# A transformer layer on eight cores: where the gather of routed rows stands in GpSimd's order

## The diff under test

The item `gat` of tile t + 3 now stands behind the transposes of tile t + 1 in the list and ahead of the scatters of tile t - 1. Before, it stood at the head of the next tile, behind those scatters and behind the two weight loads that follow a tile. The gather of the third routed tile moves from the head of the first routed tile to in front of it, which is the same place in GpSimd's order. Buffers, waits and instructions are the same.

```diff
 def routed_tile(t):
 
-    s = []
-    if t + 2 < NT + NR:
-        s.append(("gat", t + 2))
-    s += [("g", t), ("at", t - 1), ("u2", t)]
+    s = [("g", t), ("at", t - 1), ("u2", t)]
     if t + 1 < NT + NR:
         s.append(("xt", t + 1))
+    if t + 3 < NT + NR:
+        s.append(("gat", t + 3))
     s.append(("dn", t - 1))
     return s
@@
-    s += [("gat", NT), ("gat", NT + 1), ("xt", NT)]
+    s += [("gat", NT), ("gat", NT + 1), ("xt", NT), ("gat", NT + 2)]
```

## The program it belongs to

```python
mod = (_silu(c) @ wmod).reshape(8, 6, 1, -1)              # sa, ca, ga, sb, cb, gb (ga, gb kept off zero)
h = _layernorm(x) * (1 + ca) + sa
x = x + ga * attention(h)                                 # 8 heads, 2 low-rank KV heads, causal
h = _layernorm(x) * (1 + cb) + sb
shared = silu(h @ W_shared_gate) * (h @ W_shared_up) @ W_shared_down
probs = softmax(h @ W_g)
topk_scores, topk_idx = top_k(probs, 2)                   # combine[n, e]: the score, or 0
gate = silu(einsum('nd,edh->enh', h, W_gate))
up = einsum('nd,edh->enh', h, W_up)
y = einsum('enh,ehd->end', gate * up, W_down)             # H = 512, D = 1024, 8 experts
return x + gb * (shared + einsum('end,ne->nd', y, combine))
```

## The kernel as it stood

| what | value |
|---|---|
| time, median of 3 runs | 842.96 us (839.74 to 855.52) |
| the profiled execution's own time | 841.08 us |
| its span, slowest of 8 cores | 839.5 us (the others 825.0 to 838.0) |
| busy on that core: TensorE, VectorE, ScalarE, GpSimd | 613.8, 383.5, 321.6, 342.2 us |
| TensorE busy in each 40 us from 640, 680, 720, 760 | 32.93, 37.60, 39.01, 37.08 us |
| the DMA engines' busy share from 600, 640, 680, 720 (40 us each) | 0.94, 0.90, 0.80, 0.82 |
| chain that ended last, by line | scatters' DMA 12%, gathers' DMA 9% |
| gather, issue to landing, least, median, most (all gathers into `xg`) | 3.7, 7.6, 12.1 us |

### One profiled run, no edit

One profiled execution on the slowest core, in us unless ns is written; L12 is line 12 of the kernel. 1 busy time (PEld: TensorE's weight loads), 2 busy tenths in 40 slices (PEclk: granted clock), 3 DMA queues, 4 the chain that ended last, 5 costly groups with the idle time before them and its releaser, 6 DMA issues.

```text
span 839.5 us, 14623 instructions; the slowest of 8 cores (825.0 to 839.5 us)
## 1 busy us (share of the span) xinstructions
PE 613.8 (73%) x4067; PEld 284.1 (34%) x4067; DVE 383.5 (46%) x590; ACT 321.6 (38%) x424; POOL 342.2 (41%) x404
## 2 busy tenths in 40 slices
PE   0332667388588788887787597819888799999983
PEld 0332232132232222232243253405434354444441
DVE  4244446368433667776287842203322333333332
ACT  0403234276476757776323222203222233333330
POOL 2000426205600123445005572203777766666654
PEclk9999859579779978787699799959999999999998
DMA  9996098946980197989878999963989978787876
GB/s 218 250 337 220 6 180 225 170 126 146 270 149 1 41 240 185 258 204 225 219 218 194 178 218 241 225 170 75 160 133 147 146 119 131 124 127 128 128 112 87
DMA packets 72617, 141.25 MB, mean 168 GB/s; under 512 B 9408, under 2 KB 36512, under 8 KB 72544
## 3 DMA queue, kind: packets, MB, share of 16 engines
q0 software_dynamic: 47040, 62.43, 51.7%
q1 hardware_dynamic: 24192, 77.61, 27.9%
q10 hardware_dynamic: 1312, 0.28, 0.2%
HBM read 130.57 MB, written 41.42 MB: 205 GB/s over the span
## 4 chain that ended last, share of the span: by engine, by line
DMA 31%; PE 29%; issue 15%; DVE 13%; ACT 6%; POOL 4%; ACTq 1%; DVEq 0%; POOLq 0%; SPq 0%
DMA y<-yb,idx_s 12%; DMA xg<-h_rows,idx_g 9%; PE sp L930 4%; DMA wq_in<-wq 4%; PE ps L951 4%; PE ps L887 3%; PE sp L1032 3%; DVE acc L1175 3%; DMA q_aug<-bbf 2%; ACT pT L1607 2%; POOL y L758 2%; DMA xg<-h_rows 2%; PE sp L1035 1%; PE ps L1025 1%; PE ps L1032 1%
## 5 line engine op out<-in xcount | busy, mean ns | idle before, releaser
L1607 ACT ACTIVATE pT<-sp 128x1024 bf16<-128x1024 f32 (+3 forms) x160 | 140.0, 896 | 106.2 <-PE sp L930 53.5
L758 POOL DMA_INDIRECT y<-yb,idx_s x78 | 123.3, 1580 | 78.0 <-DVE yb L1463 48.6
L1035 PE MATMUL sp<-w,xT 128*128 x624 | 149.9, 384 | 2.6 <-ACT xT L1634 1.5
L1445 DVE TENSOR_TENSOR act_s<-sp,silu_s 128x512 bf16<-128x512 f32 x55 | 38.0, 691 | 170.3 <-PE sp L1035 132.6
L1634 ACT COPY xT<-ps 128x1024 bf16<-128x1024 bf16 x55 | 55.7, 1012 | 127.4 <-PE ps L1025 119.1
L930 PE MATMUL sp<-q_aug,k_aug 64*128 64x512 bf16 (+3 forms) x320 | 66.9, 413 | 36.2 <-DMA q_aug<-bbf 26.6
L1648 ACT ACTIVATE silu_s<-sp 128x512 bf16<-128x512 f32 x55 | 32.8, 597 | 149.3 <-PE sp L1035 60.9
L1035 PEld LDWEIGHTS sp<-w,xT 128*128 128x128 bf16 x624 | 59.9, 99 | 70.6 <-issue 17.4
L1463 DVE SCALAR_TENSOR_TENSOR yb<-ps,w_slot,gbv 128x512 f32<-128x512 f32 x78 | 58.6, 751 | 52.7 <-PE ps L1035 38.8
L1035 PE MATMUL ps<-w,actT 128*128 x312 | 74.9, 384 | 1.1 <-ACT actT L1640 1.1
L951 PE MATMUL ps<-pT,va 128*32 128x512 bf16 (+3 forms) x320 | 66.2, 412 | 0.0
(11 more groups left out here) (204 smaller groups left out, 880.3 us busy)
## 6 DMA issues: line engine op xcount, KB each, us to landing
wm<-wmod SPq DMA_DIRECT2D x48, 512.0 KB, 10.0
xr<-x SPq DMA_DIRECT2D x16, 512.0 KB, 16.6
w<-w_up POOLq DMA_DIRECT2D x64, 128.0 KB
w<-w_down POOLq DMA_DIRECT2D x64, 128.0 KB
xw<-x SPq DMA_DIRECT2D x16, 512.0 KB, 7.9
y<-xw SPq DMA_DIRECT2D x16, 512.0 KB, 7.5
w<-w_gate POOLq DMA_DIRECT2D x64, 128.0 KB
yb<-y SPq DMA_DIRECT2D x10, 512.0 KB, 6.8
```

Source lines behind the costliest of these rows:

```text
L758: gpsimd.indirect_dma_start(dy_half[:, :], bass.IndirectOffsetOnAxis(ap=idx_s[:, dch, r:r + 1], axis=0), yb[:, t % 2, cols], None, compute ...
L1035: m = pe.matmul(dst, lhsT, w_k[k][:].rearrange("p a b -> p (a b)")[:, bass.ds(place, 512)], start=start, stop=stop)
L1607: act.activation(pT[:, u % 4, :, 0:w], sp[u % 2][:, :, 0:w], ACT.Exp).then_inc(a_exp, 1)
```

## A guess before measuring

Routed tiles were taken as bound by a gather loop (7.2 us a tile) and a scatter loop (6.05 us), only the latter remaining. Late tiles' 6 us plus early tiles' 5 us gave 11 of 843: 832 us, range 821 to 844.

## Measured

Faster: a run takes 1.1% less time than it did.

The changed kernel takes 831.44 us (median, 826.35 to 835.15) against 842.25 us before (839.74 to 870.43, both kernels on one chip): a ratio of 0.9886, 95% interval 0.9854 to 0.9917. The medians are over all runs; from this and every later ratio the runs in a slower state, mostly with one die at a lower clock, are left out.

What follows compares the result with a forecast made beforehand.

Steps and rivals of the forecast that it cites:

- Two loops bound the routed tiles: Routed tiles: two loops through GpSimd, one of gathers and one of scatters, were said to set the time per tile.
- the gather's at about 7.2 us a tile: Gather of tile t + 3 after transposes of t + 1: 6.9 us to issue plus flight, about 14.5 us for two tiles.
- the scatter's at 6.05: Routed tiles: scatters of the same half follow one another at 6.05 us where they set the pace; this remains after the change.
- a flight of 7.6 us: Gather loop: median time taken from the table for a gather's flight, added to the 6.9 us before its issue.
- the one turn that was read: Gather loop before the change: transposes free a buffer at 672.2, the gather goes out at 678.45, 6.9 us from transposes' start.
- The late tiles win 6 us: The 23 late routed tiles: from 6.32 us each towards about 6.05 us, 23 x 0.27 = 6 us gained.
- the early ones 5: The 13 early routed tiles, beside weight loads: from 7.32 us each to 6.9 us, 13 x 0.4 = 5 us gained.
- The gather fits into GpSimd's idle time: GpSimd's queue: the gather goes out in the 2.99 us idle before the scatter of tile t - 1, 672.5 against 678.45.
- its loop falls to 8.5 us for two tiles: Gather loop after the change: some 6 us less per turn, about 8.5 us for two tiles, no longer setting the pace.
- The early tiles are held at 6.9 us: The 13 early tiles: GpSimd's own issue work and DMA engines 0.90 to 0.94 busy keep them at an estimated 6.9 us.
- The gather's packets in front of the scatter: Strongest way to a slower kernel: scatter of t - 1 lands later, 7.0 us in all 36 tiles, 12 us more, 855 us.

## Review

### Why the prediction was right

The main cause of the 1.1%: before the change, the gather into a buffer was issued behind the scatters of a tile whose results TensorE had yet to compute, so TensorE came to wait for the rows. Between 580 and 800 us it waited 18.6 us for gathered rows (mean of the 8 cores), and 10.7 us after the change, which lets the gather pass those scatters. These 7.9 us are most of the 10.5 us that the stage of the routed tiles lost. With the gather moved ahead of the two weight loads only and still behind the scatters, TensorE waited 19.4 us, an early tile (one of the first 13) took 7.17 us and a late one (one of the next 23) 6.41 us, against 7.25 and 6.34 before and 6.86 and 6.11 after the change: passing the scatters is what counts.

Point by point, as the prediction had it:

- *Two loops bound the routed tiles, the gather's at about 7.2 us a tile and the scatter's at 6.05.* That the gather's loop was the limit is right. When the scatters' wait for the tile before was taken away in the old order (odd tiles added into a second tensor), TensorE still waited 18.2 us for rows and late tiles took 6.25 us; in the new order the same step brought 1.9 us and 5.81 us. The 7.2 us were luck. They rest on a flight of 7.6 us, and that figure in the table before belongs to ten plain loads by which SyncE fills the same buffers earlier (402 to 527 us). The routed gathers took about 5 us from issue to landing (median 5.2 early and 4.8 late, on the cores whose landings are all on record). With that, 6.9 us and 5 us make 11.9 us for two tiles, 6 us each, barely over the 5.85 us that TensorE needs for a tile by itself. The loop was longer than the one turn that was read: the gather went out a median of 7.7 us (early) and 6.6 us (late) after the transposes had ended, where that turn had 6.3.
- *The late tiles win 6 us, the early ones 5, 11 in all.* Measured on the mean of the cores: 23 x 0.22 = 5 us and 13 x 0.39 = 5 us, and 10.5 us between the first and the last scatter. The late tiles settled at 6.11 us, where 6.05 us was read from two neighbouring scatters.
- *The gather fits into GpSimd's idle time, goes out 6 us earlier, and its loop falls to 8.5 us for two tiles and sets nothing any more.* This step was wrong. The gather left a median of 5.5 us after the end of the transposes that free its buffer, against 6.6 us before (late tiles). GpSimd works in order, and in front of the gather stand the scatters of an older tile, which wait for the scatters of the tile before them to land. The prediction kept the wait between scatters as a loop of its own and did not see that it holds the gather too. So TensorE's 10.7 us of waiting for rows were left. With the scatters' wait gone they fell to 1.9 us, and the gather left 0.8 us after the transposes in most late tiles; with the scatters' wait in place and all gathers but two left out, TensorE waited for no rows and took 5.85 us a tile. So after the change the scatters' wait acts through the gathers that it holds up, and to take away either was enough. The time came out all the same: scatters with a gather between them passed at 6.05 us in the rows that the prediction read and at 6.11 us after the change. The Trainium skill, "DMA: Bandwidth & Descriptors", section "Anatomy of one DMA — SWDGE (gpsimd) path", says that a DMA engine never waits on a semaphore and that each such wait is made by the issuing sequencer before dispatch; the traces agree, since a gather whose buffer had long been free followed the held scatter by 0.27 us.
- *The early tiles are held at 6.9 us by GpSimd's issue work and by DMA engines 0.90 to 0.94 busy.* The size was right (6.86), the reason in part. With the same bytes and the same instructions, but odd tiles in a second tensor, early tiles took 6.24 us, and there GpSimd went from instruction to instruction with 0.30 us between them: its issue work is 6.3 to 6.4 us a tile. The other 0.6 us went with the scatters' wait for scatters. The busy DMA engines were no bound at 6.9 us.
- *The gather's packets in front of the scatter could slow its landing, to 7.0 us a tile and 855 us.* That did not happen: scatter followed scatter at 6.11 us. But the thought had a true core. With all but two gathers left out, scatters passed at 5.71 us in the late tiles and 6.37 in the early ones, so a gather does take some 0.4 us out of each turn of the scatter loop, by GpSimd's time for it or by its packets, which the runs don't tell apart. Whether it was so before the change no run shows.

Why the gain is 1.1% and no more: the gather got past the two scatters that waited for new results, and came to stand behind two that wait for landings, where it left only 1.1 us earlier (5.5 against 6.6 us, late tiles). In the kernels with the second tensor, where scatters seldom wait, the same reordering was worth 24.9 us of the stage (250.5 to 225.6) instead of 10.5. That wait can't simply be dropped, since neighbouring tiles can add to the same row. The Trainium skill, "DMA: Bandwidth & Descriptors", section "Rules for kernel authors", says that an accumulating DMA reads its destination and writes it later, and that another write that lands in between is lost. No run here shows that loss.

### What to carry to other kernels

On an engine that issues DMAs in order, look at what stands in front of each issue: a transfer that is ready can be held by a neighbour that waits for something else, and the loop to add up is from "buffer free" to "data there", with all that the queue puts in between. Do this again for the new order: here the gather passed one pair of scatters and was held by the next, and 6 us earlier on paper were 1.1 us in the trace and 0.2 to 0.4 us a tile. Look up which transfers a flight time was taken from: here the loads of another engine into the same buffer gave 7.6 us for a gather that takes 5. The chain that ended last need not show what holds the engine that does the work: with nearly all gathers left out it was 80% scatters while TensorE hardly paused. To see which of two coupled loops binds, loosen each of them: without the scatters' wait the old order gained 3.1 us of the stage and the new one 17.5 us (between two chips, to about 3 us), and without the gathers the new one gained 14.9 us.

### What the runs showed of the hardware

A busy share of the DMA engines near 1 was no ceiling. Windows of 600 to 640 us, each on the slowest core (us, busy times and counts of PE, PEld, DVE, ACT and POOL, the granted clock, DMA share, GB/s), of the kernel before:

```profile
600.00:640.00 40.00, 34.60 (x196) 16.46 (x194) 10.97 (x15) 11.50 (x17) 29.19 (x27) 0.96 0.94 145
```

and, on another chip, of the new order with odd tiles added into a second tensor:

```profile
600.00:640.00 40.00, 37.60 (x227) 19.00 (x226) 14.33 (x21) 13.36 (x19) 34.52 (x33) 1.00 1.08 165
```

In both windows GpSimd issued all the transfers, the same kinds in both (gathers, scatters and weight loads), and more of them in the second. The rate went from 145 to 165 GB/s while the share rose from 0.94 to 1.08: the share counts the time that packets took, and a share of 0.94 did not mean that there was no room.
